# A graph kernel's edge loop: Q rows gathered as fp32 and turned two tiles at a time, with stacked halves in the first two layers

## What was changed

The Q table becomes fp32 with 64 numbers (256 bytes) per row in place of three bf16 parts (384 bytes). Two gathered tiles lie beside each other, so that one fp32 product with a 128x128 identity turns two tiles at once: tiles 0 and 2 in one, 1 and 3 in the other. The first layer's output is then two stacked halves of 256 edges, on partitions 0 to 63 and 64 to 127 of 256 columns, the second layer runs as two products on the upper and the lower 64 rows, with W2 held twice, and its output lies in halves of two PSUM banks, one of which it shares with the third layer's output; it therefore waits for the third layer of the batch before to be read out. P keeps its three parts.

```diff
-        q_tab = dram("q_tab", (SCOLS, PARTS * HID), BF16)
+        q_tab = dram("q_tab", (SCOLS, HID), F32)
...
-        w2s = sb("w2s", [HID, HID2], F32)
+        w2s = sb("w2s", [2 * HID, HID2], F32)
...
-        gat = r.take(SLOTS * TILES * PARTS * HID // 2).bitcast(BF16).rearrange("p (s j k n) -> p s j k n", s=SLOTS, j=TILES, k=PARTS)
+        gat = r.take(SLOTS * TILES * HID).rearrange("p (s c u n) -> p s c u n", s=SLOTS, c=2, u=2)
...
-        h1s = r.take(BATCH)[0:HID]
+        h1s = r.take(BATCH // 2)
...
-        H1, H2, H3, CP = banks[0:2], banks[2], banks[3], banks[6:8]
+        H1, H2, H3, CP = banks[0:2], psum[:, 2:4, 0:BATCH // 2], psum[:, 2, BATCH // 2:], banks[6:8]
...
-            sp.wait_ge(s_pq1, 4)
-            sp.wait_ge(s_pq2, 4)
-            store_table(q_tab, 0, 0, 16, s_qtab)
-            sp.wait_ge(s_pq1, 7)
-            sp.wait_ge(s_pq2, 7)
-            store_table(q_tab, 0, 16, BLOCKS, s_qtab)
+            sp.wait_ge(s_evac, PQ_AT + 4)
+            store_table(q_tab, qf, 0, 16, s_qtab)
+            sp.wait_ge(s_evac, PQ_AT + 7)
+            store_table(q_tab, qf, 16, BLOCKS, s_qtab)
...
                 for j in range(TILES):
-                    G.indirect_dma_start(out=gat[:, q, j, :, :].rearrange("p k f -> p (k f)"), out_offset=None, in_=q_tab,
+                    G.indirect_dma_start(out=gat[:, q, j % 2, j // 2, :], out_offset=None, in_=q_tab,
                                          in_offset=bass.IndirectOffsetOnAxis(ap=idx[:, q, j:j + 1], axis=0)).then_inc(landed[q], 16)
...
-                    A.activation(part(n, 0), by_half(bank, k), ACT.Copy).then_inc(s_evac, 1)
+                    A.activation(qf[:, 4 * n:4 * n + k, :], half_of(bank, 0, k), ACT.Copy)
+                    A.activation(part(n, 0), half_of(bank, 1, k), ACT.Copy).then_inc(s_evac, 1)
...
-                A.activation(h1s, H1[s][0:HID, :], ACT.Relu).then_inc(h1_out, 1)
+                A.activation(h1s, H1[s][:, 0:BATCH // 2], ACT.Relu).then_inc(h1_out, 1)
...
-                A.activation(h2s, H2, ACT.Relu, bias=b2c[:, 0:1]).then_inc(h2_out, 1)
+                A.activation(h2s.rearrange("p (u e) -> p u e", u=2), H2, ACT.Relu, bias=b2c[:, 0:1]).then_inc(h2_out, 1)
...
             def rows_q(bank, q, start):
 
-                for j in range(TILES):
-                    for k in range(PARTS):
-                        last = T.matmul(bank[0:HID, j * P:(j + 1) * P], gat[:, q, j, k, :], identb[:, :],
-                                        start=start and j == 0 and k == 0, stop=not start, skip_group_check=True)
+                for c in range(2):
+                    last = T.matmul(bank[:, c * P:(c + 1) * P], gat[:, q, c, :, :].rearrange("p u f -> p (u f)"), ident,
+                                    start=start and c == 0, stop=not start, skip_group_check=True)
+                return last
+
+            def rows_p(bank, s, u, windows, start):
+
+                return T.matmul(bank[u * HID:(u + 1) * HID, 0:BATCH // 2], windows, ohT[:, s, u * 256:(u + 1) * 256],
+                                start=start, stop=False, skip_group_check=True)
+
+            def second_layer():
+
+                for u in range(2):
+                    h = slice(u * HID, (u + 1) * HID)
+                    last = T.matmul(H2[:, u, :], w2s[h, :], h1s[h, :], start=True, stop=True)
                 return last
...
                 for u in range(2):
-                    h = slice(u * 256, u * 256 + 256)
-                    T.matmul(H1[s][0:HID, h], pw[:, s, u, :], ohT[:, s, h], start=u == 0, stop=False, skip_group_check=True)
+                    rows_p(H1[s], s, u, pw[:, s, u, :], True)
                 pe.wait_ge(landed[q], lands)
                 rows_q(H1[s], q, False).then_inc(h1_done, 1)
...
                 if later(i, 1):
                     pe.wait_ge(h2_out, i)
-                T.matmul(H2, w2s[:, :], h1s, start=True, stop=True).then_inc(h2_done, 1)
+                    pe.wait_ge(h3_out, i)
+                second_layer().then_inc(h2_done, 1)
```

More of the change, by code:

```diff
@@ L116, in build @@
         work = sb("work", [P, 7600], F32)
+        ident = work[:, 7600 - P:7600]
         flags = sb("flags", [1, 2], I32)
@@ L120, in build @@
         gidx = work[:, 1520:1520 + 5 * TILES].bitcast(I32).rearrange("p (c j) -> p c j", j=TILES)
-        r = Region(work[:, :])
-        gat = r.take(SLOTS * TILES * PARTS * HID // 2).bitcast(BF16).rearrange("p (s j k n) -> p s j k n", s=SLOTS, j=TILES, k=PARTS)
+        r = Region(work[:, 0:7600 - P])
+        gat = r.take(SLOTS * TILES * HID).rearrange("p (s c u n) -> p s c u n", s=SLOTS, c=2, u=2)
         relb = r.take(BATCH).bitcast(I16).rearrange("p (s n) -> p s n", s=2)[0:PROWS]
@@ L131, in build @@
         cst = r.take(PCOLS).bitcast(BF16).rearrange("p (u n) -> p u n", u=2)
-        h1s = r.take(BATCH)[0:HID]
+        h1s = r.take(BATCH // 2)
         h2s = r.take(BATCH)
         h3s = r.take(TILES * (HID + 1)).rearrange("p (j n) -> p j n", j=TILES)
-        grow = work[0:PROWS, 2 * TILES * PARTS * HID // 2:2 * TILES * PARTS * HID // 2 + BATCH].bitcast(I32)
+        grow = work[0:PROWS, TILES * HID:TILES * HID + BATCH].bitcast(I32)
         r = Region(work[:, :])
@@ L181, in build @@
         xc, sq, hn, x_sb = (r.take(BLOCKS * FEAT).rearrange("p (b f) -> p b f", f=FEAT) for _ in range(4))
-        r = Region(work[:, :])
-        pq = r.take(BLOCKS * PARTS * HID).bitcast(BF16).rearrange("p (h b k f) -> p h b k f", h=2, k=PARTS, f=HID)
+        r = Region(work[:, 0:7600 - P])
+        qf = r.take(BLOCKS * HID).rearrange("p (b f) -> p b f", f=HID)
+        pp = r.take(BLOCKS * PARTS * HID // 2).bitcast(BF16).rearrange("p (b k f) -> p b k f", k=PARTS, f=HID)
         idxt = r.take(BATCHES * TILES).bitcast(I32).rearrange("p (g j) -> p g j", j=TILES)
@@ L187, in build @@
         b3f = r.take(TILES * HID).rearrange("p (j n) -> p j n", j=TILES)[0:96]
-        ident = r.take(P)
         relN = r.take(BATCH).bitcast(I16).rearrange("p (c e) -> p c e", c=2)
@@ L290, in build @@
         SRC_DONE = FILLS.index(("src", 1)) + 1
+        PQ_AT = FILLS.index(("pq", 0))
         PRE = len(FILLS)
@@ L302, in part, with half_of, residue @@
         def part(n, k):
-            return pq[:, :, 4 * n:4 * n + len(groups(n)), k, :]
-        def by_half(buf, k):
-            return buf.rearrange("p (b h f) -> p h b f", h=2, f=HID)[:, :, 0:k, :]
+            return pp[:, 4 * n:4 * n + len(groups(n)), k, :]
+        def half_of(bank, h, k):
+            return bank.rearrange("p (b h f) -> p h b f", h=2, f=HID)[:, h, 0:k, :]
+        def residue(n):
+            return pqr[:, n % 2, 0:len(groups(n)) * HID].rearrange("p (b f) -> p b f", f=HID)
         block = ctx.enter_context(nc.Block())
@@ L340, in load_indices, with store_table @@
                 sp.dma_start(idx[:, q, :], idx_d[:, bass.ds(TILES * i, TILES)]).then_inc(idx_loaded[q], 16)
-            def store_table(table, h, lo, hi, landed_at):
-                sp.dma_start(table[lo * P:hi * P, :].rearrange("(b p) c -> p b c", p=P),
-                             pq[:, h, lo:hi, :, :].rearrange("p b k f -> p b (k f)")).then_inc(landed_at, 16)
-            sp.wait_ge(s_pq1, 4)
-            sp.wait_ge(s_pq2, 4)
-            store_table(q_tab, 0, 0, 16, s_qtab)
-            sp.wait_ge(s_pq1, 7)
-            sp.wait_ge(s_pq2, 7)
-            store_table(q_tab, 0, 16, BLOCKS, s_qtab)
+            def store_table(table, rows, lo, hi, landed_at):
+                sp.dma_start(table[lo * P:hi * P, :].rearrange("(b p) c -> p b c", p=P), rows[:, lo:hi, :]).then_inc(landed_at, 16)
+            sp.wait_ge(s_evac, PQ_AT + 4)
+            store_table(q_tab, qf, 0, 16, s_qtab)
+            sp.wait_ge(s_evac, PQ_AT + 7)
+            store_table(q_tab, qf, 16, BLOCKS, s_qtab)
             sp.wait_ge(s_idxd, 16)
@@ L355, in _ @@
             load_indices(1, 1)
-            store_table(p_tab, 1, 0, 16, s_ptab)
-            store_table(p_tab, 1, 16, BLOCKS, s_ptab)
+            sp.wait_ge(s_pq1, 7)
+            sp.wait_ge(s_pq2, 7)
+            prows = pp[:, :, :, :].rearrange("p b k f -> p b (k f)")
+            store_table(p_tab, prows, 0, 16, s_ptab)
+            store_table(p_tab, prows, 16, BLOCKS, s_ptab)
             sp.wait_ge(s_tab, 16)
@@ L484, in edges_general @@
                     for j in range(TILES):
-                        G.indirect_dma_start(out=gat[:, 0, j, :, :].rearrange("p k f -> p (k f)"), out_offset=None, in_=q_tab,
+                        G.indirect_dma_start(out=gat[:, 0, j % 2, j // 2, :], out_offset=None, in_=q_tab,
                                              in_offset=bass.IndirectOffsetOnAxis(ap=idx[:, 0, j:j + 1], axis=0)).then_inc(landed_gen, 16)
@@ L533, in _ @@
                                    (w1b[:, :], W1[FEAT:2 * FEAT, :]),
-                                   (w2s[:, :], W2), (w3s[:, :], W3),
+                                   (w2s[0:HID, :], W2), (w2s[HID:2 * HID, :], W2), (w3s[:, :], W3),
```

(17 more changed lines are left out.)

## The computation

```python
h = relu(layernorm(x))
msg = concat([h[dst], h[src] - h[dst]])             # per edge
e = relu(msg @ W1 + b1)                             # 64 -> 64
e = relu(e @ W2 + b2)                               # 64 -> 128
e = relu(e @ W3 + b3)                               # 128 -> 64
m = e @ W4 + b4
x = x + segment_sum(m, dst) / max(count(dst), 1)
h = relu(layernorm(x)); out = h                     # then 10 times:
out = 0.9 * segment_sum(w * out[src], dst) + 0.1 * h
return x + out / gamma
```

## Where the time went without the edit

| | before |
|---|---|
| median of three executions | 1542.79 us |
| span of the profiled execution | 1542.5 us |
| TensorE (PE) busy | 1407.6 us (91%) |
| VectorE (DVE) busy | 1073.3 us (70%) |
| ScalarE (ACT) busy | 696.6 us (45%) |
| GpSimd (POOL) busy | 819.6 us (53%) |
| chain that ended last | PE 32%, POOL 27%, DMA 14%, issue 14% |
| store of the Q table, second part (432 KB) | 4.4 us to landing |

### Its profile

How to read it: one execution, slowest core, us unless ns; L and a number is a source line. 1 busy time by engine, 2 the same in 40 slices (tenths; PEclk the granted TensorE clock), 3 DMA queues, 4 the chain that set the end, 5 groups by cost and what they waited for, 6 DMA issues and landing times.

```text
span 1542.5 us, 40571 instructions
## 1 busy us (share of the span) xinstructions
PE 1407.6 (91%) x11335; PEld 905.3 (59%) x11335; DVE 1073.3 (70%) x2886; ACT 696.6 (45%) x1208; POOL 819.6 (53%) x810
## 2 busy tenths in 40 slices
PE   1599999999999999999999999999689999999998
PEld 1466555555656565555555555555585666666665
DVE  9877776777677767777777777775683666666664
ACT  1555555555555555555555555554282222222221
POOL 6577777777777777777777777775120000000000
PEclk9599999999999999999999999999699999999999
DMA  1433333332333333332333333332000000000000
GB/s 44 121 66 62 62 62 63 61 64 60 64 62 64 62 64 62 62 62 62 63 63 62 62 63 61 64 62 45 11 0 1 1 1 0 0 0 0 0 0 11
DMA packets 132216, 69.41 MB, mean 45 GB/s; under 512 B 99724, under 2 KB 118803, under 8 KB 132190
## 3 DMA queue, kind: packets, MB, share of 16 engines
q0 software_dynamic: 25088, 38.59, 12.8%
q1 hardware_dynamic: 106338, 29.99, 9.4%
q10 hardware_dynamic: 764, 0.50, 0.1%
HBM read 64.73 MB, written 4.27 MB: 45 GB/s over the span
## 4 chain that ended last, share of the span: by engine, by line
PE 32%; POOL 27%; DMA 14%; issue 14%; SPq 6%; DVE 6%; ACT 1%; POOLq 0%; DVEq 0%; ACTq 0%
POOL work L470 27%; PE psum L1342 23%; DMA work<-q_tab,idx 9%; DMA idx<-idx_d 6%; SPq L373 6%; PE psum L1173 3%; PE psum L1292 2%; PE psum L1326 1%; DVE stats L689 1%; DVE work L960 1%; ACT C L634 1%; PE psum L1200 1%; PE psum L1223 1%; PE psum L1193 0%; PE psum L1214 0%
## 5 line engine op out<-in xcount | busy, mean ns | idle before, releaser
L470 POOL DMA_INDIRECT work<-q_tab,idx x784 | 773.7, 987 | 245.1 <-issue 221.9
L1342 PE MATMUL psum<-C,sT 128*96 128x512 bf16 (+3 forms) x1750 | 363.5, 357 | 1.8 <-ACT C L634 1.8
L591 ACT ACTIVATE work<-psum 128x500 bf16<-128x500 f32 x392 | 230.1, 587 | 146.2 <-DVE C L841 72.2
L1342 PEld LDWEIGHTS psum<-C,sT 128*96 128x96 bf16 (+1 forms) x1750 | 204.2, 123 | 134.0 <-issue 38.5
L841 DVE TENSOR_TENSOR C<-work,C 128x500 bf16 x392 | 169.2, 432 | 143.8 <-issue 136.1
L825 DVE TENSOR_SCALAR work<-iota_c,key 128x500 bf16<-128x500 f16 x784 | 245.1, 376 | 0.0
L1223 PE MATMUL psum<-work 128*128 128x500 bf16 x784 | 239.8, 374 | 0.0
L1200 PE MATMUL psum<-work,w2s 64*128 64x512 f32 x392 | 222.0, 647 | 0.0
L1173 PE MATMUL psum<-identb,work 128*64 128x128 bf16 x2352 | 169.3, 222 | 56.4 <-DMA work<-q_tab,idx 53.6
L1173 PEld LDWEIGHTS psum<-identb,work 128*64 128x64 bf16 x2352 | 138.9, 110 | 105.6 <-DMA work<-q_tab,idx 105.5
L1193 PE MATMUL psum<-w3s,work 128*128 128x64 f32 x1568 | 198.4, 270 | 0.0
(11 more groups left out here) (154 smaller groups left out, 1244.7 us busy)
## 6 DMA issues: line engine op xcount, KB each, us to landing
work<-rel_d SPq DMA_DIRECT2D x196, 96.0 KB
work<-q_tab,idx POOLq DMA_INDIRECT x784
work<-p_tab SPq DMA_DIRECT2D x392, 12.0 KB
idx<-idx_d SPq DMA_DIRECT2D x196, 2.0 KB
q_tab<-work SPq DMA_DIRECT2D x1, 768.0 KB, 4.9
p_tab<-work SPq DMA_DIRECT2D x1, 768.0 KB, 6.0
q_tab<-work SPq DMA_DIRECT2D x1, 432.0 KB, 4.4
p_tab<-work SPq DMA_DIRECT2D x1, 432.0 KB, 7.3
```

The costliest lines, as they stand in the source:

```text
L470: G.indirect_dma_start(out=gat[:, q, j, :, :].rearrange("p k f -> p (k f)"), out_offset=None, in_=q_tab, in_offset=bass.IndirectOffsetOnAx ...
L591: A.activation(cst[:, u, :], CP[u][:, 0:PCOLS], ACT.Copy).then_inc(cst_made[u], 1)
L1342: last = T.matmul(banks[par][0:3 * FEAT, 0:w], y3[tp][0:k, b, :, :].rearrange("p k f -> p (k f)"), C[0:k, b * NODES + at:b * NODES + at + ...
```

## Measured

Run time went up by 0.9%.

The changed kernel took 1557.65 us, the median of five executions (1550.82 to 1560.2), against 1544.56 us (1541.56 to 1547.1) for the kernel before: 1.009 times as long, 95% interval 1.0068 to 1.0113. It is slower, and the time lies above the predicted range. Every ratio here is to executions of the kernel before on the same chip. The experiments ran on two chips, 2 and 13, where the kernel before took 1537.17 and 1537.06 us and was not profiled. One slow execution of it on chip 13, of 2622.56 us, is left out of the ratios.

What follows compares the result with a forecast made beforehand. The prediction took GpSimd's issue of 784 back-to-back gathers to bound the edge loop. From 1542.8 us it took about 4 for an earlier first gather and a shorter tail: 1539 us, range 1526 to 1545.

Steps and rivals of the forecast that it cites:

- the bound: Edge loop: GpSimd's 784 gathers stand back to back, 987 ns issue and about 0.31 us gap each, no visible wait removable.
- where TensorE's gain goes: Edge loop: about 150 us freed on TensorE, off the path, so TensorE only waits longer for the same gathers.
- the ends: Before and after the gathers: they start about 1 to 2 us sooner, and the tail is an estimated 2 us shorter.
- the rows: Rival theory for the gathers' loss, raised after measuring: gathers of 256-byte rows issue less evenly by themselves; no chance given.
- the slower case that was named: Edge loop: TensorE's step exceeds four gathers' 5.2 us, some 0.1 us per batch, about 1560 us; slower by over 0.5%: 0.09.

## Review

### Why the prediction was wrong

**The main cause.** The kernel became slower because VectorE's long one-hot operations moved onto the starts of GpSimd's gathers, which wait for them. With the change the 784 gathers kept GpSimd busy 792.6 us in place of 773.7, with the same median (945 and 946 ns), and from the first gather's start to the last's it took 20.0 us longer, more than the whole loss of 13.5 us in the profiled executions. With four products that nothing reads put into each batch on TensorE, the changed kernel's node sums came 3.39 us (median) after the turns, about as late as before (3.37). The gathers then took 774.4 us and the kernel 1539.57 us, 1.0017 times the kernel before on the same chip. The changed kernel itself measured 1.009 and, in a second measurement, 1.0158.

**Right: the bound, and where TensorE's gain goes.** It was said that gathers stand back to back and set the loop, and that TensorE's savings would only turn into waiting. TensorE's busy time fell from 1407.6 to 1275.1 us, and its waits for gathers rose from 53.6 to 179.3 us. The turns and the second layer gave back 110 us, less than the estimated 150, which off the path cost nothing.

**Right in sign, and partly in size: the ends.** The first gather came 4.2 us sooner (1 to 2 were forecast) and the stretch behind the last was 2.3 us shorter (2 were forecast). The first gain was partly given back at once, and that part is inside the 20.0 us: one gather took 4.17 us, where the longest before took 2.29, and one waited 1.31 us for its indices. During the 4.17 us and the 2.29 us VectorE ran one operation behind the other almost without a gap; what held that one gather was not tested.

**Not the rows.** With the rows made 384 bytes long again in the changed kernel the loss stayed: 1.0169 times the kernel before, where the changed kernel measured 1.009 and 1.0158 in its two measurements, the second on another chip. A small part of the loss could still hide in that spread.

**Not the slower case that was named.** The forecast had TensorE's step becoming too long, through the second layer's new wait or a falling clock. The wait for the third layer's output cost 13.4 us of idle time on TensorE in all, the clock was granted at 0.98 to 1.00 in the changed kernel's loop, and TensorE waited 179.3 us for the gathers. The 1560 us named for that case stands near the measured 1557.65 us by chance.

**It was TensorE's timing, without the rest of the change.** The kernel before, with 8 of its 12 turns of a batch left out, took 1572.13 us, 2.3% more than with them, at 801.4 us of gather time. A shift three quarters as large, with 6 turns left out (335 ns sooner in place of 447), cost only 0.33%, and its gathers took 769.0 us: the loss follows where the one-hots fall, not how much work is removed.

**What stays open.** The size of the changed kernel's loss differs between its two measurements (0.9% and 1.6%): in the second the kernel before took 7.5 us less, without a profile of it, and the changed kernel 4.6 us more. The kernel before with four turns left took 9.9 us longer than the changed kernel on the same chip. Of the 8.4 us between their profiled executions, 4.1 are the later first gather (56.6 against 52.5 us) and 4.2 the gathers' time (801.4 against 797.2). Why a one-hot that begins 30 to 60 ns ahead of a gather sometimes delays it and sometimes not is open.

### What to carry to other kernels

When an engine issues back to back, a mean duration above the median is time to be explained before anything is predicted: list what the other engines run when the long ones start. Taking work from an engine off the path moves all that it triggers, and where a collision depends on phase the sum of removed work need not tell even the sign. Long VectorE operations beside a stream of GpSimd gathers are worth making shorter. Here four short pieces with one tensor input each took the low one-hot's share from 29.8 to 7.2 us, but other operations took part of its place, and the kernel ended level with the one before the change.

### What the runs showed of the hardware that was not expected

- A gather whose issue falls inside a running 128x512 VectorE tensor_tensor takes up to 1.53 us in place of 0.94, and one issued ahead of that operation, even by 0.28 us, takes 0.95: only the start of the gather is exposed.
- A tensor_scalar with one tensor input delays a gather by the same rule: 44 of the 89 that met a 128x500 count one-hot lost 0.05 to 0.14 us.
- A 128x512 one-hot that begins up to 30 ns ahead of a gather is itself the one that takes longer, 0.75 us in place of 0.69.
- The median issue time of 128 rows was the same for both lengths tried: 947 ns for rows of 384 bytes and 945 ns for 256 in the changed kernel (948 when it was run again).
- Two fp32 second-layer products on the upper and lower 64 rows took 0.70 us together (median), where the single one of 512 columns took 1.12.
